# A fused four-layer graph kernel: setup products, first arguments, last closing sums and the flag moved in the order of work

## The edit

In the prologue VectorE does five sort rounds, then prepares the weights for the setup products, sorts a sixth round, takes the first setup results and sorts the last round. TensorE does the setup products ahead of the transposed counts and the ranking. The first two argument products and exponentials stand between the Chebyshev products, and of tile 1's sort rounds three instead of four stand ahead of x1. The last tile's closing sums are done by VectorE (close_last) instead of GpSimd, and the flag is computed ahead of the last unit's tree.

```diff
--- before.py
+++ after.py
@@ -634,7 +634,6 @@
 
             periods(pool, period)
             product(NT - 1, UNITS - 1, (1 + UNITS - 1) % 2, prod[1])
-            close_sums(*of(NT // 2 - 1, 1))
 
 
 
@@ -752,28 +751,27 @@
             act.wait_ge(tables_in, 32)
             act.wait_ge(consts_in, N_CONST)
             copy_adjT(*t0)
-            copy_cntT(*t0)
-            ln_square(lnA, 1, xc, sq)
-
             act.activation(setup[:, 0:1], c32s[:, C_BIAS:C_BIAS + 1], ACT.Exp).then_inc(setup_act, 1)
             act.wait_ge(setup_dve, 3)
             act.activation(einv[:, :], b2p[:, :], ACT.Exp, scale=-1.0)
             act.activation(setup[:, 1:4], setup[:, 1:4], ACT.Exp).then_inc(setup_act, 1)
             act.wait_ge(setup_act, 2)
             act.activation(setup[:, 4:7], setup[:, 1:4], ACT.Ln, bias=1.0).then_inc(setup_act, 1)
+            copy_cntT(*t0)
+            ln_square(lnA, 1, xc, sq)
+            copy_hT(0, 0)
+            for j in range(2):
+                copy_ranked(*t0, j)
             act.wait_ge(setup_dve, 4)
             act.activation(setup[:, 9:10], setup[:, 8:9], ACT.Exp).then_inc(setup_act, 1)
             act.wait_ge(setup_act, 4)
             act.activation(setup[:, 10:11], setup[:, 9:10], ACT.Ln, bias=1.0).then_inc(setup_act, 1)
-            for j in range(2):
-                copy_ranked(*t0, j)
+            twice_b3(*t0)
+            rbf(0, 0, 0)
             copy_permT(*t0)
-            copy_hT(0, 0)
-            twice_b3(*t0)
             twice_b2(*t0)
+            rbf(0, 0, 1)
             copy_d1(*t0)
-            rbf(0, 0, 0)
-            rbf(0, 0, 1)
             ln_square(lnA, 2, xc, sq)
             copy_hT(0, 1)
 
@@ -1062,11 +1060,8 @@
             t0 = of(0, 0)
             pe.wait_ge(tables_in, 32)
             adjT(*t0)
-            cntT_mm(*t0)
-            delta(*t0)
+            pe.wait_ge(consts_in, N_CONST)
             pe.wait_ge(wz_done, WZ)
-            rank_mm(*t0)
-            pe.wait_ge(consts_in, N_CONST)
 
             pe.wait_ge(setup_dve, 1)
             pe.wait_ge(setup_act, 1)
@@ -1079,17 +1074,20 @@
             pe.matmul(ps_v2[:, 0:1], w2bd[:, :], setup[:, 4:5], start=True, stop=True)
             pe.matmul(ps_v2[:, 1:2], wpos2[:, :], setup[:, 5:6], start=True, stop=False)
             pe.matmul(ps_v2[:, 1:2], wneg2[:, :], setup[:, 6:7], start=False, stop=True).then_inc(setup_pe, 1)
+            cntT_mm(*t0)
+            delta(*t0)
+            rank_mm(*t0)
+            hT_(0, 0)
             rank_parts(*t0, 0)
             rank_parts(*t0, 1)
+            cheb(0, 3, None, hT_done, 1, g3_pe)
+            arg(0, 0, 0)
             permT(*t0)
-            hT_(0, 0)
-            cheb(0, 3, None, hT_done, 1, g3_pe)
             cheb(0, 2, b3x2, g3_done, 1, g2_pe)
+            arg(0, 1, 0)
             cheb(0, 1, b2x2, g2_done, 1, g1_pe)
+            cheb(0, 0, d1, g1_done, 1, g0_pe)
             pe.wait_ge(setup_dve, 4)
-            arg(0, 0, 0)
-            cheb(0, 0, d1, g1_done, 1, g0_pe)
-            arg(0, 1, 0)
             arg(0, 2, 0)
             layer1(0, 0, 0)
             hT_(0, 1)
@@ -1152,12 +1150,12 @@
                     steps(4 * u + 3)
 
             periods(pe, period)
+            pe.wait_ge(check_step, CHECKS * NT + 1)
+            pe.transpose(ps_a[0:1, 0:128], bad[:, :], ident).then_inc(flag_pe, 1)
             sT_mm(*of(NT // 2 - 1, 1), False)
             sperm(*of(NT // 2 - 1, 1))
 
             pe.wait_ge(osum_done, NT)
-            pe.wait_ge(check_step, CHECKS * NT + 1)
-            pe.transpose(ps_a[0:1, 0:128], bad[:, :], ident).then_inc(flag_pe, 1)
 
             def body(pe):
                 pe.wait_ge(gw_in, 32)
@@ -1374,6 +1372,19 @@
                     dve.scalar_tensor_tensor(out=b, in0=w[:, :, 0:2, :], scalar=einv[:, 0:1], in1=a, op0=ALU.add, op1=ALU.mult)\
                         .then_inc(t2_done, 1)
 
+            def close_last(T, p):
+
+                dve.wait_ge(lq_done, LQ_PARTS * (T + 1))
+                dve.tensor_tensor(lq[p][:, :, 0:256], lq[p][:, :, 0:256], lq[p][:, :, 256:512], ALU.add).then_inc(stail_step, 1)
+                dve.wait_ge(sT_pe, T)
+                dve.wait_ge(stail_step, TAIL * T + 1)
+                dve.tensor_tensor(sT[:, :, :], lq[p][:, :, 0:128], lq[p][:, :, 128:256], ALU.add).then_inc(stail_step, 1)
+                dve.wait_ge(stail_step, TAIL * T + 2)
+                dve.tensor_tensor(sT[:, :, :], sT[:, :, :], kmat[:, :, :], ALU.add).then_inc(stail_step, 1)
+                for n, (o, r) in enumerate(((QE, 80), (QE + 80, 32), (QG, 4))):
+                    dve.wait_ge(stail_step, TAIL * T + 3 + n)
+                    dve.tensor_tensor(sT[:, :, 0:r], sT[:, :, 0:r], lq[p][:, :, o:o + r], ALU.add).then_inc(stail_step, 1)
+
             def combine(T, k, p):
 
                 dve.wait_ge(sperm_pe, T + 1)
@@ -1384,13 +1395,9 @@
                 dve.tensor_tensor(ofin[p][:, :, :], osum[:, :, :], x3[p][:, :, :], ALU.add).then_inc(ofin_done, 1)
 
             t0 = of(0, 0)
-            for r in range(TOP // 8):
+            for r in range(5):
                 sort_round(*t0, r)
             dve.wait_ge(wz_done, WZ)
-            counts(*t0)
-            lnA1(*t0)
-            split_parts(*t0)
-
             dve.wait_ge(tables_in, 32)
             dve.wait_ge(consts_in, N_CONST)
             dve.tensor_scalar(betat[:, :], betac[:, :], 0.1, None, ALU.mult)
@@ -1407,16 +1414,21 @@
                 m = dve.scalar_tensor_tensor(out=th[r, 1, r], in0=thin[r, 3, :], scalar=-3.0, in1=thin[r, 1, :],
                                              op0=ALU.mult, op1=ALU.add)
             m.then_inc(setup_dve, 1)
+            sort_round(*t0, 5)
+            dve.wait_ge(setup_pe, 1)
+            dve.tensor_scalar(b2p[:, :], ps_v1[:, 3:4], b2c[:, 0:1], None, ALU.add).then_inc(setup_dve, 1)
+            dve.tensor_scalar(setup[:, 7:8], ps_v1[:, 1:2], b1c[:, 0:1], 40.0, ALU.add, ALU.subtract)
+            dve.tensor_scalar(setup[:, 1:4], ps_v1[:, 0:3], b1c[:, 0:1], 60.0, ALU.add, ALU.min).then_inc(setup_dve, 1)
+            sort_round(*t0, 6)
+            counts(*t0)
+            lnA1(*t0)
+            split_parts(*t0)
             ln_var(lnA, 1, sq, var)
             ranks(*t0)
             perms(*t0)
             ln_out(lnA, 1, xc, rstd, hcur[:, :, :], lnA["h"])
             count_adj(*t0)
 
-            dve.wait_ge(setup_pe, 1)
-            dve.tensor_scalar(b2p[:, :], ps_v1[:, 3:4], b2c[:, 0:1], None, ALU.add).then_inc(setup_dve, 1)
-            dve.tensor_scalar(setup[:, 7:8], ps_v1[:, 1:2], b1c[:, 0:1], 40.0, ALU.add, ALU.subtract)
-            dve.tensor_scalar(setup[:, 1:4], ps_v1[:, 0:3], b1c[:, 0:1], 60.0, ALU.add, ALU.min).then_inc(setup_dve, 1)
             dve.wait_ge(setup_pe, 2)
             dve.wait_ge(setup_dve, 3)
             dve.tensor_scalar(setup[:, 11:12], ps_v2[:, 1:2], 9.9, None, ALU.subtract)
@@ -1436,10 +1448,12 @@
                                       ALU.mult, ALU.add)
             m.then_inc(setup_dve, 1)
             dve.wait_ge(setup_dve, 7)
+            sort_round(*of(0, 1), 0)
+            sort_round(*of(0, 1), 1)
             check_ranked(*t0)
-            for r in range(4):
-                sort_round(*of(0, 1), r)
+            sort_round(*of(0, 1), 2)
             cheb_x1(*t0)
+            sort_round(*of(0, 1), 3)
             sort_round(*of(0, 1), 4)
             degrees(*t0)
             ln_var(lnA, 2, sq, var)
@@ -1507,9 +1521,6 @@
                     steps(4 * u + 3)
 
             unrolled(period)
-            for i in range(2):
-                tree(NT - 1, UNITS - 1, (1 + UNITS - 1) % 2, i)
-            combine(*of(NT // 2 - 1, 1))
             dve.wait_ge(counted_done, NT)
             dve.wait_ge(check_step, CHECKS * NT)
             dve.tensor_reduce(setup[:, 0:1], top[:, :], AX.X, ALU.max)
@@ -1526,6 +1537,10 @@
             dve.tensor_reduce(flagf[:, :], ps_a[0:1, 0:128], AX.X, ALU.max).then_inc(flag_dve, 1)
             dve.wait_ge(flag_dve, 1)
             dve.tensor_scalar(flagi[:, :], flagf[:, :], 0.0, None, ALU.is_gt).then_inc(flag_dve, 1)
+            for i in range(2):
+                tree(NT - 1, UNITS - 1, (1 + UNITS - 1) % 2, i)
+            close_last(NT - 1, 1)
+            combine(*of(NT // 2 - 1, 1))
 
             def body(dve):
                 dve.memset(gones, 1.0)
```

## The program it belongs to

```python
h = relu(layernorm(x)); x = x + h@th0 + (L@h)@th1 + z2@th2 + z3@th3   # Chebyshev, z_next = 2 L z - z_prev
h = relu(layernorm(x)); x = x + relu(d^-1/2 (A+I) d^-1/2 (h @ Wk))     # graph convolution
h = relu(layernorm(x)); x = x + softmax(beta*cos(h,h) + mask + 10*A) @ h
h = relu(layernorm(x))
e = exp(-10 * (A[..., None] - centers)**2)       # 150 radial basis functions for each edge
w = ssp(ssp(e @ W1 + b1) @ W2 + b2)              # ssp(v) = softplus(v) - log 2
x = x + h * sum_j w[i, j]
```

## The kernel as it stood

| what | us |
|---|---|
| median of 3 executions (lowest, highest) | 1343.13 (1341.39, 1343.70) |
| profiled execution, its own time | 1343.85 |
| its span in the profile | 1342.0 |
| busy: PE, DVE, ACT, POOL | 1244.3, 1231.9, 1266.0, 783.2 |
| a sort round in the prologue, start of one to start of the next (12.46 to 14.54) | 2.08 |
| an addition of 128x256 float32 on DVE (L1384) | 0.42 |
| flag operations at the end, start of the first to end of the last (1338.56 to 1340.53) | 1.97 |
| last DMA of the output, issue | 1338.67 |

### Its profile

The page is one execution under the profiler, slowest core; times in us unless marked ns, Lnnn a source line. Parts: engine busy times, 40 slices in busy tenths (PEclk is TensorE's granted clock), DMA queues, the critical chain, the costliest instruction groups (busy, mean ns, idle before and its releaser), DMA issues.

```text
span 1342.0 us, 33796 instructions
## 1 busy us (share of the span) xinstructions
PE 1244.3 (93%) x10255; PEld 662.6 (49%) x10255; DVE 1231.9 (92%) x4996; ACT 1266.0 (94%) x1927; POOL 783.2 (58%) x1173
## 2 busy tenths in 40 slices
PE   3899999999999999999999999999999999999985
PEld 2545455455545445545445554545554554554532
DVE  6799999999999999999999999999999999999764
ACT  1599999999999999999999999999999999999994
POOL 1156656666666656666566665666666655666664
PEclk9999999999999999999999999999999999999997
DMA  2000111110011110001111001111001111000000
GB/s 68 21 18 16 29 33 33 33 33 4 28 32 32 32 32 12 24 28 32 32 32 29 7 28 32 32 32 32 4 28 32 32 32 32 14 22 28 20 13 16
DMA packets 78683, 35.57 MB, mean 27 GB/s; under 512 B 37392, under 2 KB 78352, under 8 KB 78608
## 3 DMA queue, kind: packets, MB, share of 16 engines
q1 hardware_dynamic: 78608, 34.78, 9.2%
HBM read 22.19 MB, written 12.58 MB: 26 GB/s over the span
## 4 chain that ended last, share of the span: by engine, by line
PE 49%; ACT 27%; issue 12%; DVE 11%; POOL 1%; ACTq 0%; POOLq 0%; DVEq 0%
PE ps_v L898 12%; PE ps_v L909 9%; ACT hbuf L658 7%; ACT wbuf L663 6%; PE ps_a L935 5%; ACT sbuf L653 5%; PE ps_a L945 4%; PE ps_arg L888 4%; DVE srt_w L1207 3%; PE ps_b L1040 3%; PE ps_b L1059 2%; DVE srt L1200 2%; ACT sq L675 2%; ACT pexp L741 2%; ACT ranked L712 2%
## 5 line engine op out<-in xcount | busy, mean ns | idle before, releaser
L653 ACT ACTIVATE sbuf<-ps_v,b1c 128x1024 f32<-128x1024 f32 x288 | 338.0, 1174 | 17.8 <-PE ps_v L898 17.8
L898 PE MATMUL ps_v<-ebuf,w1z 64*128 64x512 f32 x1152 | 331.5, 643 | 0.0
L658 ACT ACTIVATE hbuf<-sbuf 128x1024 f32<-128x1024 f32 x288 | 323.0, 1122 | 0.0
L909 PE MATMUL ps_v<-hbuf,w2bd 64*64 64x512 f32 x2304 | 315.5, 618 | 3.4 <-ACT wbuf L663 3.3
L663 ACT ACTIVATE wbuf<-ps_v 128x1024 f32<-128x1024 f32 x288 | 309.2, 1074 | 2.2 <-PE ps_v L909 2.2
L1374 DVE SCALAR_TENSOR_TENSOR t<-wbuf,einv,t 128x512 f32<-128x512 f32 x288 | 217.1, 754 | 1.4
L522 POOL TENSOR_TENSOR var<-var,eps 128x4 f32<-128x4 f32 x128 | 36.9, 289 | 297.0 <-DVE var L1280 297.0
L649 ACT ACTIVATE ebuf<-ps_arg 128x512 f32<-128x512 f32 x288 | 190.9, 663 | 2.7 <-PE ps_arg L888 2.7
L888 PEld LDWEIGHTS ps_arg<-ranked,c16s 128*128 128x128 f16 x1792 | 82.8, 98 | 218.5 <-issue 216.1
L565 POOL TENSOR_TENSOR prod<-t 128x256 f32<-128x256 f32 x160 | 129.4, 809 | 89.3 <-DVE t L1374 89.3
L1207 DVE MATCH_REPLACE8 srt_w<-srt,srt_w 128x128 f32<-128x128 f32 x640 | 169.5, 279 | 0.0
(11 more groups left out here) (200 smaller groups left out, 2465.0 us busy)
## 6 DMA issues: line engine op xcount, KB each, us to landing
adj_t<-in_adj SPq DMA_DIRECT2D x32, 256.0 KB, 2.9
adj_c<-in_adj SPq DMA_DIRECT2D x32, 256.0 KB, 3.4
x_t<-in_x SPq DMA_DIRECT2D x32, 128.0 KB, 2.9
x_h<-x SPq DMA_DIRECT2D x32, 128.0 KB, 1.7
x_h<-h SPq DMA_DIRECT2D x32, 128.0 KB, 1.7
out<-ofin SPq DMA_DIRECT2D x32, 128.0 KB, 2.0
c16s<-in_table SPq DMA_DIRECT2D x1, 576.0 KB, 4.8
c32s<-in_table SPq DMA_DIRECT2D x1, 387.0 KB, 5.4
```

What stands on the lines that cost most here:

```text
L653: act.activation(sbuf1[q][:, :], ps_v1[:, :], ACT.Exp, bias=b1c[:, 0:1]).then_inc(s1_done, 1)
L658: act.activation(hbuf[q][:, :], sbuf1[q][:, :], ACT.Ln, bias=1.0).then_inc(h_done, 1)
L898: m = pe.matmul(ps_v1[:, 512 * i:512 * i + 512], w1z[k, i, :], e_of(u)[k, :], start=True, stop=True)
L909: m = pe.matmul(ps_v2[o, 512 * e:512 * e + 512], w2bd[k, k], hbuf[q][k, 512 * i:512 * i + 512], start=True, stop=True)
```

## On the chip

The edit hardly moved the run time (-0.17%).

The changed kernel takes 1341.53 us (median of 22 executions, 1337.90 to 1343.08), the kernel before 1343.26 us (22 executions, 1341.39 to 1344.79). The ratio is 0.9983, 95% interval 0.9978 to 0.9989: 2.3 us faster, between 1.5 and 3.0; the medians themselves lie 1.7 us apart. The profiled execution of the changed kernel took 1337.9 us (span 1336.1), the fastest of the 22, so its span must not be set against that of before as if it were the gain. (wbuf in the table is what the logarithm behind a unit's second layer writes; tree is VectorE's first multiplication of it.)

What follows compares the result with a forecast made beforehand. The prediction took both ends of the kernel as bound by dependency chains, not throughput, with nothing changed between: 1343.1 - 1.5 (fill) - 1.0 (drain, net) = 1340.6 us, range 1337.8 to 1343.3.

Steps and rivals of the forecast that it cites:

- The closing sums: End of the kernel: moved from GpSimd to VectorE they take about 2.4 us instead of 4.3, 1.9 us saved.
- The flag: End of the kernel: computed ahead of the last unit, it pushes the last tree back, giving back 0.9 us.
- The fill: Prologue: x1 near 40.0 us, degrees near 45.5, graph convolution and first period 1.5 us earlier, not 3.7.
- The loss by the clock: Ahead of the graph convolution: TensorE idles some 5 us longer, speeds up later, gives back about 4 us, for 1344.5 us.

## Afterwards

### Why the prediction was right in its sum and wrong in one of its steps

The forecast was 1340.6 us, 2.5 us faster; measured were 1341.5 us and 2.3 us. That the sum came out is luck: two errors cancelled in it. The prologue brought 3.0 us where 1.5 were forecast, and the end of the kernel lost 0.8 to 1.1 us where 1.0 was to be saved.

**The main cause.** The gain is the new prologue's: alone it makes the kernel 3.0 us faster (ratio 0.9978). The closing sums on VectorE alone bring 1.5 to 1.8 us (0.9989). The flag ahead of the last unit's tree alone costs 2.6 us (1.002), and takes back more than the closing sums save. With the flag put back to the end, and the rest of the change kept, the kernel was 4.7 us faster than before (0.9965), twice the gain of the change as made.

**The fill: the order of events was right, its size too small.** The prediction said that x1 would come at 40.0 us, that VectorE would idle ahead of it, that the sort round moved behind x1 would then stand before the degrees, which come at 45.5, and that 1.5 us would be left. With the new prologue alone the profile had x1 at 39.99 us after 3.27 us of idling, the degrees at 45.30, and the graph convolution at 49.06 us, 1.7 us ahead of the kernel before. That is an execution in which TensorE stayed at half speed. But the median gain was 3.0 us, and in the changed kernel's profiled execution the graph convolution came 4.65 us earlier. The prediction took TensorE's speed as that of before throughout the prologue, and named its clock only as a way to lose. In the changed kernel's profiled execution the clock rose near 31.4 us; groups of Chebyshev products fell from 0.95 to 0.56 us, x1 came at 37.00 us and the graph convolution at 46.07 us:

```profile
31.40:41.50 10.10, 7.28 (x54) 5.61 (x52) 9.73 (x65) 4.50 (x9) 0.00 (x0) 1.00 0.24 66
41.50:51.80 10.30, 5.73 (x21) 3.93 (x22) 6.88 (x38) 1.04 (x2) 2.57 (x5) 0.54 0.00 0
51.80:60.00 8.20, 7.82 (x57) 3.32 (x56) 5.28 (x16) 7.93 (x14) 2.90 (x4) 0.96 0.00 0
```

(Busy times of the changed kernel by stretch, from its profiled execution; the third number from the end is the granted clock. It went back to 0.50 in the idle time ahead of the graph convolution and up again at 51.9 us.) Four traces of kernels with this prologue and no fillers were taken. Two have the early rise and the graph convolution at 46.05 and 46.07 us, two do not and have it at 49.05 and 49.06 us. The lead stays: when the first unit's wbuf (what the logarithm behind its second layer writes) is ready, the first two are 4.7 us ahead of the kernel before (55.69 and 55.71 us against 60.36), the others 1.7 and 2.0 (58.70 and 58.39). None of the three traces with the old prologue has a rise before 56.6 us. TensorE has the setup products early in the new prologue and was busy for 10.3 to 10.6 of the 16.4 us ahead of 31.4 us, against 7.6 in the kernel before; but it was 10.3 and 10.6 in the two executions with the early rise and 10.6 in both without it, so this does not tell which of them get it.

How many of the timed executions had the early rise is not recorded, but there is a sign of it. The record of the clock begins at its first change, so an execution with an early rise and the fall behind it has 10 us more of recorded half speed, and a lower mean. Of the changed kernel's 22 executions, 12 have a mean granted clock of 0.986 to 0.988 and a median of 1339.6 us; the other 10 have 0.989 to 0.993 and a median of 1342.2 us. These are 3.6 and 1.1 us below the kernel before. The parts add up to much the same, as an estimate: 4.7 or 1.7 to 2.0 us for the prologue, plus 1.5 to 1.8 for the closing sums, minus 2.6 for the flag, gives 3.6 to 3.9 or 0.6 to 1.2 us. It is a sign and no proof: the profiled execution with the new prologue alone, where the clock rose only at 42.6 us and fell again at 46.0, has 0.988 as well.

**The loss by the clock, the strongest way to the other side, did not come.** The prediction feared that TensorE, idling some 5 us longer ahead of the graph convolution, would come to speed later and give back 4 us. It did idle longer (6.05 us in the changed kernel's profile, 4.9 and 4.4 us in the two late executions, 0.99 us before), and with the early rise it did fall back to half speed up to 51.9 us. But none of the four traces with this prologue came to speed later than the kernel before, where the products' lengths fall at 56.6 us: their rises lie between 51.9 and 56.3 us, and the lead at the graph convolution was still whole at the first unit's wbuf. That half speed has a price all the same: with 37 products that nobody uses in TensorE's waits in the prologue the changed kernel took 1337.2 us (ratio to the kernel before 0.9960, against 0.9983 without them). Of these 3.1 us the traces show 2.2 to 2.5 us against the executions without the early rise and nothing against those with it; where the rest comes from is open.

The Trainium skill, page "TensorE: Matmul & The Clock Gate", section "What's actually happening", says that the array's clock falls to half when the engine has been idle, and that the number of slow products at the start differs from run to run of one kernel. The traces agree on both: in the changed kernel's profile the granted clock goes to 0.50 in the idle time ahead of the graph convolution, and the first layer's products behind it take 2.08 us against 1.13 us later; and the same point of the same prologue was reached at 46 us in two traces and at 49 us in two others.

**The closing sums: right.** Predicted 1.9 us saved; the way from the logarithm to the transpose went from 4.35 to 2.58 us, and the move alone measured 1.5 to 1.8 us.

The Trainium skill, page "GPSIMD Engine Reference", section "4.1 Engine selection", puts two-input elementwise work on GpSimd at about twice VectorE's time. The trace agrees: the 128x512 addition took 1.26 us there and 0.69 us here, and the 128x256 one 0.73 and 0.42 us.

**The flag: the step that failed.** The prediction had it push the last tree back by 0.9 us and do nothing else. It costs 2.6 us alone and 2.4 us in the changed kernel (4.7 us faster with the flag at the end, 2.3 with it ahead, from two sets of runs), by two routes: a delay of the tree that is up to twice as long, and a later landing of the output, on which the prediction put no price.

- The tree is delayed by 1.1 to 2.0 us. The prediction set the flag's 2 us against a wbuf of the last unit that came late, as in the kernel before, where TensorE took 1.98 us for the last unit's second layer, at half speed, and VectorE idled 1.07 us. The flag takes 2.2 us of VectorE's time at the new place. In four of the eight profiles (the kernel before among them) that second layer took 1.79 to 1.99 us, in the four others (the changed kernel among them) 1.09 us; wbuf was then ready at 1318.80 us, and VectorE, busy with the last norm up to 1318.66 us, had no idle time into which the flag would fit. From the start of the last norm to the tree it is 1.1 us in a profile without the flag ahead of the tree and with the fast layer, 1.8 to 2.0 us in the four with the slow one, and 3.1 us in all three with the flag ahead. Up to the end of the last addition 1.0 to 1.5 us of the delay are left (13.4 us against 12.3 and 11.9 with the closing sums on VectorE, 15.1 against 14.1 with them on GpSimd). Placed after the last tree, where VectorE waits 2.4 us for the logarithm, the flag delays nothing.
- The output took longer to land. In the four profiles with the flag at the end it landed 2.0 to 2.3 us after its issue, in the four with the flag computed earlier 3.4 to 3.9 us. From the end of the last addition to the end of the span it is 3.3 to 3.4 us and 4.6 to 5.0 us, so this route costs 1.2 to 1.7 us.

The last unit's second layer, in the kernel before and in the changed one:

```profile
1323.48 1.98 PE L909 MATMUL ps_v<-hbuf,w2bd 64*64 64x512 f32 x8 [1.64 <-ACT wbuf L663]
```

```profile
1316.63 1.09 PE L907 MATMUL ps_v<-hbuf,w2bd 64*64 64x512 f32 x8 [1.64 <-ACT wbuf L662]
```

The second route, from the two DMA views of the stretch in which the output lands, before and after:

```profile
DMA  0000000000000003899898986100000000000000
...
q1 hardware_dynamic: 528, 0.13, 21.1%
...
out<-ofin SPq DMA_DIRECT2D x1, 128.0 KB, 2.0
```

```profile
DMA  9987886200000000000000000001000100000000
...
q1 hardware_dynamic: 385, 0.09, 17.8%
q8 instruction: 1, 0.02, 4.0%
```

In the kernel before (1338.6 to 1341.2 us) only the output moves. In the changed one (1332.2 to 1334.6 us) an instruction packet lies beside it, 4.0% of 16 engines over 2.4 us or 1.5 us of one engine, and the last of the output moves only when that is over. From 1333.0 us on that is 33 packets:

```profile
q1 hardware_dynamic: 33, 0.01, 3.8%
```

33 of 528 is one sixteenth, what one of the 16 engines has if they share the store evenly. The longer the packets beside the output, the later it landed, in all eight profiles: none and 2.0 us (two profiles), 0.4 to 0.5 us of one engine and 2.2 to 2.3 us (two), 1.1 to 1.5 us (one of them with a second packet of 0.6) and 3.4 to 3.9 us (four).

With the flag at the end no engine can take its branch before the flag is there, about when the output has landed, and no such packet of q8 shows before the landing. With the flag known, engines go past the branch while the output is on its way, and the code behind it is fetched then. The packet and the late rest of the output are shown in each trace. That the rest waits behind it on the same DMA engine is inferred from their order and from the 33 packets; that this fetch belongs to the branch is inferred from its time alone, as no kernel without the branch was run. The prediction was right that taking the flag's 2.0 us from the end gains nothing: they ran beside the landing (1340.53 against about 1340.7 us).

How the flag's cost splits is known from the traces only: 1.0 to 1.5 us of delay and 1.2 to 1.7 us of landing, 2.2 to 3.2 us in sum, where 2.4 and 2.6 were measured. With the flag after the last tree the kernel was 3.8 us faster than before, with the flag at the end 4.7, and the intervals (2.4 to 5.0 and 3.1 to 6.2) overlap.

### What to carry to other kernels

Work off the critical path at the end is free only where it was: ask what an engine that gets there sooner will start (here its next code, into the output's transfer) and whether the engine that takes the work had idle time at the new place. In a prologue, look at which speed TensorE has, product by product, in more than one trace: here the same prologue had one part of its products at double speed in two traces of four, and that was worth 2.7 to 3.0 us. And when several small moves are made at once, time them apart, since a sum that comes out as forecast can hide one that costs more than another saves.

### What the runs showed of the hardware that was not expected

- In the first stretch of a trace the granted clock can read 1.00 while TensorE works at half speed: 0.95 us for a Chebyshev group at 34 us in the kernel before and 0.56 us for the same group at full speed. The record is only right from its first change on; the length of the products tells.
- Near the end, where the pipeline's stages drain, the granted clock fell for some microseconds in the trace before as well as in the trace after, before the last units were done, and the last unit's second layer took 1.98 us in one and 1.09 in the other. Part of the difference of two profiles is that, not the change. The unchanged periods differ too: the profile with only the closing sums moved has its first unit's wbuf at the same time as the kernel before (60.33 and 60.36 us) and is 0.9 us ahead of it late in the last period (1303.18 against 1304.09 us), with nothing changed up to there.
- The landing of one 128 KB store went from 2.0 us to 3.4 to 3.9 us with an instruction packet of 1.1 to 1.5 us beside it.
- The flag operation that writes bad, on 128x1 elements, took VectorE 0.67 us ahead of the tree where it took 0.22 us at the end of the kernel before; a GpSimd product of 0.65 us ran in the same 0.7 us. Why is open.
